# An adaLN block on one core: side products moved in front of the weighted sum, the down product in two, the finished sum copied after the second exponential

## What was changed

Side products are made in place 0 for nearly all kinds, at most one moved product per key tile, and in place 0 the product is now issued in front of the weighted sum. The gate and up products are spread over ten key tiles; the down product is two halves, in two key tiles. ScalarE copies the finished sum (`o_out`) behind the second exponential (and a side product in place 0) instead of behind the fourth. VectorE's and GpSimd's steps of the second rounding are moved along; those of its tiles 2 and 3 end in the next chunk.

```diff
@@ misc
             if c + 2 < NCH:
-                places = ((0, 4, 0), (0, 6, 0), (0, 7, 0), (1, 0, 0)) if c == 0 else ((0, 0, 1), (0, 1, 1), (0, 3, 1), (0, 7, 1))
+                places = ((0, 4, 0), (0, 6, 0), (0, 7, 0), (1, 0, 0)) if c == 0 else ((0, 0, 0), (0, 1, 0), (0, 3, 0), (0, 7, 0))
 ...
-                for key, when in (("T1", (0, 4, 1)), ("O", (0, 6, 1)), ("T2", (2, 1, 1))):
+                for key, when in (("T1", (0, 4, 1)), ("O", (0, 6, 0)), ("T2", (2, 1, 0))):
 ...
-                places = ((2, 2, 1), (2, 4, 1), (2, 6, 1), (3, 0, 1))
+                places = ((2, 3, 0), (2, 6, 0), (3, 0, 0), (3, 3, 0))
                 if here in places and c < LAST:
                     return ("gate", c - 1, places.index(here))
-                places = ((2, 3, 1), (2, 5, 1), (2, 7, 1), (3, 1, 1))
+                places = ((2, 4, 0), (2, 7, 0), (3, 1, 0), (3, 4, 0))
                 if here in places and c < LAST:
                     return ("up", c - 1, places.index(here))
             if c >= 2:
-                places = ((1, 3, 1), (1, 4, 1), (1, 6, 1))
+                places = ((1, 1, 0), (1, 3, 0), (1, 4, 0))
                 if here in places:
                     return ("hT", c - 2, places.index(here))
-                if here == (1, 7, 1):
-                    return ("down", c - 2)
+                places = ((1, 6, 0), (1, 7, 0))
+                if here in places:
+                    return ("down", c - 2, places.index(here))
@@ TensorE
-            def down(f):
+            def down(f, h):
+                ps = free(("down", f, h))
+                pe.wait_ge(s_emp, RN[("hT", f, FT - 1)] + 1)
+                narrow(ps, f, range(2 * h, 2 * h + 2)).then_inc(s_full, 1)
 ...
                         if ahead < TK:
                             mx(2 * ahead + idx // 2, idx % 2)
+                        if idx % 2 == 1 and misc(i, kt, idx // 2):
+                            others(misc(i, kt, idx // 2))
                         if idx == 1:
                             if kt > 0:
                                 weighted(i, kt - 1)
                             elif i > 0:
                                 weighted(i - 1, KT - 1)
-                        if idx % 2 == 1 and misc(i, kt, idx // 2):
-                            others(misc(i, kt, idx // 2))
@@ ScalarE
-                        if kt == 0 and idx == NR - 1 and i > 0:
-                            o_out(i - 1)
                         if idx % 2 == 1 and misc(i, kt, idx // 2):
                             others(misc(i, kt, idx // 2))
+                        if kt == 0 and idx == 1 and i > 0:
+                            o_out(i - 1)
@@ GpSimd
             for c in range(NCH):
                 f = c - 1
+                if c >= 2:
+                    for t in (2, 3):
+                        h_scaled(t, 2 * (f - 1) + 2)
+                    h_step(2, QT * (f - 1) + 3)
+                    h_rounded(2, QT * (f - 1) + 3, QT * (f - 1) + 3, 0)
 ...
+                if c >= 2:
+                    h_step(3, QT * f)
+                    h_rounded(3, QT * f, QT * f, 0)
 ...
-                    for t in (2, 3):
-                        h_scaled(t, 2 * f + 2)
-                    for t in (2, 3):
-                        h_step(t, QT * f + t + 1)
-                        h_rounded(t, QT * f + t + 1, QT * f + t + 1, 0)
@@ VectorE
-                    places = ((2, 5, 0), (2, 7, 0), (3, 2, 0), (3, 4, 1))
+                    places = ((2, 5, 1), (3, 0, 1), (3, 3, 1), (3, 7, 0))
                     if here in places:
                         h_max(places.index(here), s_hh, QT * f + places.index(here) + 1)
 ...
-                    places = ((3, 1, 1), (3, 2, 1), (3, 6, 1), (3, 7, 0))
+                    places = ((3, 2, 1), (3, 4, 1))
                     if here in places:
                         t = places.index(here)
                         h_power(t, s_hq0, QT * f + t + 1, QT * f + t + 1)
+                if c >= 2:
+                    places = ((0, 0, 1), (0, 2, 1))
+                    if here in places:
+                        t = 2 + places.index(here)
+                        h_power(t, s_hq0, QT * (f - 1) + t + 1, QT * (f - 1) + t + 1)
```

More of the change, by code:

```diff
@@ L647, in narrow, with down_all @@
                 return last
-            def down(f):
+            def down(f, h):
+                ps = free(("down", f, h))
+                pe.wait_ge(s_emp, RN[("hT", f, FT - 1)] + 1)
+                narrow(ps, f, range(2 * h, 2 * h + 2)).then_inc(s_full, 1)
+            def down_all(f):
                 ps = free(("down", f))
@@ L681, in others @@
                 elif key[0] == "down":
-                    down(key[1])
+                    down(key[1], key[2])
             for i in range(STEPS - 1):
@@ L729, in _ @@
             x_turn(("T2", LAST, 1), e_xq, 2, range(2, 4))
-            down(LAST - 1)
+            down_all(LAST - 1)
             gate_up(LAST, 2)
@@ L833, in h_out, with y_out @@
                 put(hqT[0:rows, m, :], ps[0:rows, :]).then_inc(s_emp, 1)
-            def y_out(f):
-                ps = full(("down", f))
+            def y_out(f, h):
+                ps = full(("down", f, h))
                 need(act, s_res, f)
-                put(y0[:, :, :].rearrange("p t d -> p (t d)"), ps[:, :]).then_inc(s_emp, 1)
+                put(y0[:, 2 * h:2 * h + 2, :].rearrange("p t d -> p (t d)"), ps[:, 0:2 * P]).then_inc(s_emp, 1)
             def flat(key, out, after=None):
@@ L871, in others @@
                 elif key[0] == "down":
-                    y_out(key[1])
+                    y_out(key[1], key[2])
             def o_out(i):
@@ L945, in _ @@
             x_out(1)
-            y_out(LAST - 1)
+            flat(("down", LAST - 1), y0[:, :, :].rearrange("p t d -> p (t d)"), (s_res, LAST - 1))
             tanh_of(LAST, 2)
@@ L1005, in final @@
             def final(f):
-                pool.wait_ge(s_emp, RN[("down", f)] + 1)
+                pool.wait_ge(s_emp, RN[("down", f, 1) if f < LAST - 1 else ("down", f)] + 1)
                 need(pool, s_out, 16 * f)
@@ L1156, in _ @@
                     h_rounded(0, QT * f + 1, QT * f + 1, RN[("hT", f - 1, FT - 1)] + 1 if f > 0 else 0)
+                    normed(NG * c + 2)
                     gated(f, 3, QT * f + 4)
-                    normed(NG * c + 2)
                     h_step(1, QT * f + 2)
                     h_rounded(1, QT * f + 2, QT * f + 2, 0)
-                    for t in (2, 3):
-                        h_scaled(t, 2 * f + 2)
-                    for t in (2, 3):
-                        h_step(t, QT * f + t + 1)
-                        h_rounded(t, QT * f + t + 1, QT * f + t + 1, 0)
             for h in range(2):
@@ L1416, in side @@
                         p_stats(cc + 1, places.index(here))
-                    if here == ((2, 6, 0) if c == 0 else (0, 2, 1)):
+                    if here == ((2, 6, 0) if c == 0 else (0, 4, 1)):
                         p_eps(cc + 1)
@@ L1431, in side @@
                 if 1 <= c < LAST:
-                    places = ((2, 5, 0), (2, 7, 0), (3, 2, 0), (3, 4, 1))
+                    places = ((2, 5, 1), (3, 0, 1), (3, 3, 1), (3, 7, 0))
                     if here in places:
                         h_max(places.index(here), s_hh, QT * f + places.index(here) + 1)
-                    if here == (2, 7, 1):
+                    if here == (3, 1, 1):
                         h_scales(slice(0, 2 * FB), QT * f + 2, 2 * f + 1)
-                    if here == (3, 5, 0):
+                    if here == (3, 7, 1):
                         h_scales(slice(2 * FB, 4 * FB), QT * f + 4, 2 * f + 2)
-                    places = ((3, 1, 1), (3, 2, 1), (3, 6, 1), (3, 7, 0))
+                    places = ((3, 2, 1), (3, 4, 1))
                     if here in places:
```

## What the kernel has to compute

```python
h = layernorm(x) * (1 + ca) + sa
q, k, v = split(h @ Wq.T), split(h @ Wk.T + bk), split(h @ Wv.T)
attn = softmax(einsum('bhqd,bhkd->bhqk', q, k) / sqrt(8))
x = x + ga * (merge(einsum('bhqk,bhkd->bhqd', attn, v)) @ Wo.T + bo)
h = layernorm(x) * (1 + cb) + sb
g, y = q4(h) @ q4(w_gate).T, q4(h) @ q4(w_up).T
x = x + gb * (q4(silu(g) * y) @ q4(w_down).T)   # q4: scale per 16 values, rounded to the grid 0 .. 6
```

## The kernel as it stood

| | |
|---|---|
| time, median of 3 runs | 903.71 us (903.36 to 903.93) |
| profiled execution: its own time, its span | 904.05 us, 902.3 us |
| PE busy | 831.8 us (92%) |
| DVE busy | 755.2 us (84%) |
| ACT busy | 658.4 us (73%) |
| POOL busy | 361.5 us (40%) |
| PE, DVE, ACT in 358 to 462 us | 100.43, 90.59, 83.58 us of 104 |
| chain that ended last | PE 72%, DVE 17%, ACT 6% |

### Its profile

One profiled execution on the slowest core, in us unless ns is written; L12 is line 12 of the kernel. 1 busy time (PEld: TensorE's weight loads), 2 busy tenths in 40 slices (PEclk: granted clock), 3 DMA queues, 4 the chain that ended last, 5 costly groups with the idle time before them and its releaser, 6 DMA issues.

```text
span 902.3 us, 14117 instructions
## 1 busy us (share of the span) xinstructions
PE 831.8 (92%) x5050; PEld 336.9 (37%) x5050; DVE 755.2 (84%) x1017; ACT 658.4 (73%) x1304; POOL 361.5 (40%) x370
## 2 busy tenths in 40 slices
PE   5599899999999999999999999999999999999975
PEld 3243333333333433344333433344333433334444
DVE  6497997888898789987898789887898889895776
ACT  6016677878878788877878788777877787787841
POOL 2001153153583627634583627534581528433000
PEclk9559999999999999999999999999999999999976
DMA  3910300041113001041113001041110000000000
GB/s 112 272 34 2 118 24 13 25 130 48 36 48 106 25 2 37 13 129 48 48 49 106 13 1 37 14 129 36 48 48 13 13 19 19 13 2 1 25 1 23
DMA packets 33228, 42.53 MB, mean 47 GB/s; under 512 B 3908, under 2 KB 18696, under 8 KB 33160
## 3 DMA queue, kind: packets, MB, share of 16 engines
q1 hardware_dynamic: 33160, 41.65, 15.8%
HBM read 22.24 MB, written 18.87 MB: 46 GB/s over the span
## 4 chain that ended last, share of the span: by engine, by line
PE 72%; DVE 17%; ACT 6%; issue 3%; DMA 1%; SPq 0%; POOL 0%; DVEq 0%; POOLq 0%; ACTq 0%
PE ring L504 27%; PE o_ps L411 24%; DVE nm L1235 10%; PE ring L411 9%; PE ring L408 5%; ACT prob L911 5%; PE mx L467 4%; ACT osb L752 1%; PE mx L411 1%; DMA kparts<-prob 1%; PE ring L528 1%; DVE hsc L1335 1%; DMA kop<-kparts 0%; DVE hmax L1330 0%; DVE qop L1178 0%
## 5 line engine op out<-in xcount | busy, mean ns | idle before, releaser
L1235 DVE TENSOR_REDUCE nm<-mx 128x1 f32<-128x1024 f32 x512 | 613.3, 1215 | 113.3 <-PE mx L467 107.7
L911 ACT ACTIVATE prob<-ring 128x512 f32<-128x512 f32 x992 | 529.3, 602 | 115.8 <-PE ring L504 111.5
L467 PE MATMUL mx<-kop,qop 62*128 62x512 f32 x1024 | 397.0, 466 | 17.7 <-DMA kop<-kparts 8.7
L504 PE MATMUL ring<-qop,kop 64*128 64x512 f32 x992 | 373.3, 452 | 15.1 <-ACT prob L911 12.7
L411 PE MATMUL o_ps<-prob,vst 128*9 128x512 f32 (+1 forms) x2112 | 270.1, 583 | 12.5 <-ACT osb L752 11.2
L504 PEld LDWEIGHTS ring<-qop,kop 64*128 64x128 f32 x992 | 162.7, 185 | 278.2 <-ACT prob L911 233.6
L467 PEld LDWEIGHTS mx<-kop,qop 62*128 62x128 f32 x1024 | 170.6, 191 | 52.3 <-DVE nm L1235 36.2
L411 PEld LDWEIGHTS o_ps<-prob,vst 128*9 128x9 f32 x2112 | 32.2, 88 | 88.9 <-ACT prob L911 49.2
L1072 POOL TENSOR_TENSOR attn<-nsb,rden 128x128 f32<-128x128 f32 x31 | 12.7, 409 | 128.2 <-DVE rden L1250 128.2
L1085 POOL TENSOR_SCALAR tg<-gc 128x352 f32<-128x352 f32 x24 | 33.3, 1388 | 20.2 <-DVE gc L1343 20.2
L752 ACT ACTIVATE shift<-ring 32x128 f32<-32x128 f32 x32 | 8.6, 267 | 41.5 <-PE ring L408 41.1
(11 more groups left out here) (178 smaller groups left out, 789.5 us busy)
## 6 DMA issues: line engine op xcount, KB each, us to landing
qop<-qparts SPq DMA_DIRECT2D x64, 128.0 KB, 3.8
kop<-kparts SPq DMA_DIRECT2D x32, 256.0 KB, 3.9
kparts<-parts SPq DMA_DIRECT2D x14, 512.0 KB, 3.6
qparts<-parts SPq DMA_DIRECT2D x14, 512.0 KB, 4.7
xin<-in_L_attn_x SPq DMA_DIRECT2D x8, 256.0 KB, 3.3
qop<-shift SPq DMA_DIRECT2D x128, 4.0 KB
xres<-in_L_attn_x SPq DMA_DIRECT2D x8, 256.0 KB, 2.8
out<-res SPq DMA_DIRECT2D x7, 256.0 KB, 2.6
```

The costliest lines, as they stand in the source:

```text
L467: last = nc.tensor.matmul(mxbank(("mx", u))[:, half * 512:(half + 1) * 512], qop[rows, 2 * g + v, q * P:(q + 1) * P].bitcast(F32R), kop[ro ...
L504: nc.tensor.matmul(free(("st", i, kt, idx))[:, :], kop[at:at + SROWS, 2 * g + r // 2, kt * P:(kt + 1) * P].bitcast(F32R), qop[at:at + SROW ...
L911: nc.scalar.activation(prob[:, kt % 2, head(i, kt, idx), :], ps[:, :], ACT.Exp, scale=SCALE).then_inc(s_emp, 1)
L1235: v.tensor_reduce(nm[:, j % 2, col:col + 1], mxbank(("mx", u))[:, :], AX_X, ALU.max, negate=True).then_inc(s_mxe, 1)
```

## Timing with the edit

Slower: a run takes 3.2% more time than it did.

The changed kernel takes 932.94 us (median of 4 runs, 930.99 to 935.62) against 903.82 us for the kernel before in the same comparison: ratio 1.0325, 95% interval 1.0296 to 1.0354. It is slower by 29.1 us, in the direction forecast, and 0.94 us outside the range. The miss is smaller than the spread of the changed kernel itself: two of its four runs (930.99 and 931.77) lie inside the range.

What follows compares the result with a forecast made beforehand. The TensorE and ScalarE loop bounds the steady part. Moves cost 5.2 us per full chunk, net 4.5 after the early copy; with partial chunks and −1 in the first, +24, less a few for vector work: 925 us, range 913 to 932.

Steps and rivals of the forecast that it cites:

- the loop: Steady part: TensorE and ScalarE wait on each other, 2.65 us per bare key tile; a place 0 product adds its whole time.
- issuing the product in front of the weighted sum fills no wait: Place 0: the product's bank comes free with the same fourth exponential, so the weighted sum only begins later.
- stalls outside the loop: Waits beyond the TensorE and ScalarE loop: the forecast's sum had no term for them.
- the moves: Side products moved to place 0: 5.2 us per full chunk, of which 2.8 for eight gate and up products.
- the early copy: Finished sum: removes the 0.57 us wait, delays the third exponential about 0.25; 0.3 back in two steps, 0.7 per chunk.
- the 3 us taken off for the vector work moved out of the late fourth step: Late fourth step of a chunk: moving vector work out may return a few us, so 925 was taken.
- The two halves of the down product: Down product of a full chunk: splitting it costs 0.3 us.
- The strongest other side: Place 0 product fills TensorE's wait for the exponential, so only the sum's wait goes: near 892 us; faster had chance 0.08.

## Review

### Why the prediction was right in direction and outside its range

Place 0 is behind the second score product of a key tile (128 keys), ahead of the weighted sum; place 1 is behind the fourth. The main cause of the measured slowdown is the place of the side products. With everything else of the change kept and the moved products put into place 1 of the same key tiles, the kernel took 895.0 us instead of 932.94; with gate and up alone put there, 916.15. The early copy of the finished sum works the other way, 8.4 us (895.33 with it alone, from 903.7). 37.9 − 8.4 = 29.5 against 29.1 measured.

- **Right: the loop.** The forecast said that a product in place 0 lengthens its key tile by its whole own time, since TensorE waits for ScalarE's exponentials, does the product and the weighted sum, and only then gives ScalarE the third score. A gate tile went from 3.09 to 3.43 us (forecast 3.45), and moving 48 of these products back gave 16.8 us.
- **Right: issuing the product in front of the weighted sum fills no wait.** With this order alone the kernel before took 907.36 us, not less. What the forecast did not have is that the order matters together with the place: with the changed places and the old order the kernel took 946.76, 13.8 more than the change, because ScalarE's copies then stand in the loop as well.
- **Failed: stalls outside the loop were put at nothing.** The forecast's 24 us were about 30 for the moves less about 6 given back by the early copy (0.7 in each of seven chunks, 1 in the first). The moves cost 37.9. In the profiled run 8.5 us of that are stalls that the sum had no term for: four of about 1.25 us (4.60 against 3.35), where the turned maxima wait for VectorE's split; 1.1 us for the one at the lower clock; and in chunk 1 a wait of 1.35 us for the rounded x, which the move had brought forward, with 1.1 us of lower clock behind it (that interval took 4.37 us against 3.24 elsewhere). 4 × 1.25 + 1.1 + 1.35 + 1.1 is about 8.5. They hang on the place as well: with all moved products in place 1 these waits are gone. Without them and the lower clock behind them the run would have lain inside the range.
- **Mis-sized: the early copy.** It was given 0.3 us in two steps of a chunk, with a delay of 0.25 for the third exponential. The delay is 0.09, the gain 0.49 in such a step, and 8.4 in all.
- **About right: the 3 us taken off for the vector work moved out of the late fourth step.** In the kernel before, the last key tile of that step was held by VectorE's maximum in chunks 1 to 6 (3.34 us, 0.7 over a bare 2.65); after the change that tile is bare and the one before it takes 2.90. That is 0.45 back in each of six chunks, 2.7 us in all, read from the rows below. No run has this part alone.

The two tiles, before (458.35 to 461.69) and after (472.97 to 475.89), on PE:

```profile
458.35 1.05 PE L411 MATMUL o_ps<-prob,vst 128*9 128x512 f32 x8
...
461.03 0.50 PE L467 MATMUL mx<-kop,qop 62*128 62x512 f32 x1 [0.17 <-DVE nm L1235]
...
461.69 1.05 PE L411 MATMUL o_ps<-prob,vst 128*9 128x512 f32 x8
```

```profile
472.97 1.04 PE L412 MATMUL o_ps<-prob,vst 128*9 128x512 f32 x8
...
475.22 0.50 PE L468 MATMUL mx<-kop,qop 62*128 62x512 f32 x1 [0.31 <-DVE nm L1244]
...
475.89 1.04 PE L412 MATMUL o_ps<-prob,vst 128*9 128x512 f32 x8
```

The wait for the rounded x in chunk 1, after the change:

```profile
216.41 0.63 PE L409 MATMUL ring<-ident,xq 128*128 128x128 f32 x4 [1.35 <-POOL xq L1055]
```

Put together: 925 forecast, 8.5 for the stalls and 2.5 off for the larger gain of the copy (8.4 instead of 5.9) make 931, where the profiled run took 934.12. About 3 us are left, which the moved products cost beyond their price (an estimate, as a remainder). The two halves of the down product are a part of them: 4.18 us each over a bare 2.65, 3.06 together, where the whole product took 5.17 in one tile before, 2.52 over; that is 0.54 in each of six chunks, where the forecast had 0.3.

The strongest other side, an end near 892 us if the product filled a wait, falls with the chain of the changed kernel, in which the side product is a link, and with 907.36 for the order alone.

The four stalls with VectorE are real and sized, and their cause is argued, not tried alone: the split's two operations took 0.64 and 1.19 us beside GpSimd instead of 0.17 and 0.18, GpSimd's work stands there since the change, and over the traces the stall came only where both were long. Issuing the maxima behind the weighted sum again (933.51 us) did not cure it.

### What to carry to other kernels

Where two engines pass work back and forth through a few banks, first write down the loop: who waits for whom, and how long one round is without extras. Extra work is free only in the arc where the engine that does it is not being waited for; here behind the last score product, while ScalarE has two exponentials left, and not ahead of the first score after the weighted sum. The difference between two places, a third of a microsecond for a gate product, times some hundred products and with the stalls that came along, was 38 us. Look also at what the other engines do where the work is moved to: a product that is made earlier can wait for its input (1.35 us here), and a small vector operation that gates it can fall beside a long one of GpSimd. And a change of several parts can hide a gain: the early copy alone made the kernel 0.9% faster and was buried under the rest.

### What the runs showed of the hardware that was not expected

- VectorE's operations on 128x16 numbers took 0.64 and 1.19 us instead of 0.17 and 0.18 when GpSimd's tensor operations ran beside them, and ended 0.04 us after those. The kernel before shows the same (0.61 us in the third step of chunks 1 to 6, ending 0.03 us after GpSimd's operation), without a stall. The profile books this as length of the instruction, not as a wait.
- Of the four stalls of TensorE of 1.15 us one was followed by a granted clock of 0.50, the lower of its two levels (1.2 of 2.4 GHz), for the next 2.4 us, and the others were not: the intervals after it took 3.79 and 3.73 us in chunks 4 and 5, and 4.89 in chunk 3. The wait of 1.35 us in chunk 1 was followed by 0.58 over 219 to 221 us (interval 4.37 us); with gate and up in place 1 the same interval of 4.66 us came before it, and the clock did not fall (3.24).
- Exponentials of 128x512 in a row come every (2.06 − 0.60) / 3 = 0.49 us, although a single one takes 0.60.
